# Attention over feature maps: values of the first half and the next batch's projections woven on TensorE

### What is the reference?

```python
qkv = jnp.einsum('oc,bchw->bohw', w_in, x) + b_in[None, :, None, None]
q, k, v = jnp.split(qkv, 3, axis=1)
scores = jnp.einsum('bchw,bcHW->bhwHW', q, k).reshape(b, h, w, h * w) / math.sqrt(c)
attn = jax.nn.softmax(scores, axis=-1).reshape(b, h, w, h, w)
h = jnp.einsum('bhwHW,bcHW->bchw', attn, v)
out = jnp.einsum('oc,bchw->bohw', w_out, h) + b_out[None, :, None, None]
return out + x
```

### Which lines change?

TensorE does one chunk of values of half 0 and then three projection tiles, four times over, where it did four chunks and then twelve tiles. So that the first tiles find their input, ScalarE rounds the first half of x within the second scores, and GpSimd splits it ahead of the residual and the sums. The order lists of ScalarE and VectorE (E exponential, R rounding, P projection tile, M subtraction of the maximum) are changed to fit.

```diff
-    ACT_ORDER = "E0 E1 R0 E2 R1 E3 P0 R2 P1 P2 P3 P4 R3"
-    DVE_ORDER = "M0 M1 M2 M3"
-
-    ACT_ORDER_FIRST = "P0 E0 P1 P2 E1 P3 R0 P4 P5 E2 P6 R1 P7 E3 P8 R2 P9 R3"
-    DVE_ORDER_FIRST = "M0 P0 M1 P1 P2 M2 P3 P4 P5 M3 P6 P7"
+    ACT_ORDER = "P0 P1 P2 E0 E1 R0 P3 P4 P5 R1 E2 E3 P6 R2 P7 P8 R3"
+    DVE_ORDER = "M0 M1 P0 P1 P2 M2 P3 P4 P5 M3 P6"
+
+    ACT_ORDER_FIRST = "P0 P1 P2 P3 P4 P5 E0 R0 E1 R1 P6 E2 P7 R2 P8 E3 R3"
+    DVE_ORDER_FIRST = "P0 P1 P2 P3 M0 P4 P5 M1 M2 P6 M3 P7"
...
                 for c in range(CHUNKS):
                     split_p(h, 0, c)
+                if not last:
+                    split_x(b + 1, 0)
                 if not first:
                     add_residual(b - 1, 1, 1 - par)
                 sum_chunk(h, 0, 1)
                 if not last:
-                    for th in range(HALVES):
-                        split_x(b + 1, th)
+                    split_x(b + 1, 1)
...
                     if kt < early + 2:
                         round_p(h, 0, CHUNKS - 2 + kt - early)
+                    if kt == early + 3 and not last:
+                        round_x(b + 1, 0)
                 if not last:
-                    for th in range(HALVES):
-                        round_x(b + 1, th)
+                    round_x(b + 1, 1)
...
-            def values(b, j, par):
+            def values(b, j, par, chunks=range(CHUNKS)):
 
                 h = HALVES * b + j
-                for kt in range(KT):
+                for kt in [CHUNK * c + k for c in chunks for k in range(CHUNK)]:
...
-                values(b, 0, par)
-                if not last:
-                    for t in range(PROJ):
-                        project(b + 1, 1 - par, t)
+                for c in range(CHUNKS):
+                    values(b, 0, par, [c])
+                    if not last:
+                        for t in range(c * PROJ // CHUNKS, (c + 1) * PROJ // CHUNKS):
+                            project(b + 1, 1 - par, t)
```

### What does the profiler show before the change?

The page is one execution under the profiler, slowest core; times in us unless marked ns, Lnnn a source line. Parts: engine busy times, 40 slices in busy tenths (PEclk is TensorE's granted clock), DMA queues, the critical chain, the costliest instruction groups (busy, mean ns, idle before and its releaser), DMA issues.

```text
span 1781.3 us, 27877 instructions
## 1 busy us (share of the span) xinstructions
PE 1768.8 (99%) x8506; PEld 1492.7 (84%) x8506; DVE 1382.3 (78%) x2582; ACT 1176.3 (66%) x1793; POOL 1439.9 (81%) x644
## 2 busy tenths in 40 slices
PE   9999999999999999999999999999999999999997
PEld 8788888888888888888888888888888888888886
DVE  5777877778777788777787777877778877778778
ACT  5676666676666666757667667666666666765764
POOL 1998777977779877789777797777987778877787
PEclk9999999999999999999999999999999999999999
DMA  2011111011110111010110101111011110011100
GB/s 74 11 38 48 47 35 47 12 47 47 47 36 24 35 47 47 35 37 21 47 47 35 47 12 47 47 36 46 13 46 47 47 35 28 31 47 47 35 24 36
DMA packets 36353, 68.51 MB, mean 38 GB/s; under 512 B 2800, under 2 KB 3184, under 8 KB 36336
## 3 DMA queue, kind: packets, MB, share of 16 engines
q1 hardware_dynamic: 35664, 68.30, 10.9%
q10 hardware_dynamic: 672, 0.00, 0.0%
HBM read 34.74 MB, written 33.55 MB: 38 GB/s over the span
## 4 chain that ended last, share of the span: by engine, by line
PE 96%; DVE 2%; POOL 1%; ACT 1%; issue 0%; DVEq 0%; POOLq 0%
PE ring L674 58%; PE pv L738 37%; POOL e_lo L282 1%; DVE s L533 0%; DVE mx L509 0%; PE pv L754 0%; ACT g_hi L365 0%; PE pv L747 0%; POOL x_lo L276 0%; POOL dsum L289 0%; ACT e_hi L393 0%; ACT s L386 0%; PE ring L779 0%; DVE m L482 0%; DVE den L518 0%
## 5 line engine op out<-in xcount | busy, mean ns | idle before, releaser
L282 POOL TENSOR_TENSOR e_lo<-s,e_hi 128x1024 fp32r<-128x1024 f32 x256 | 608.0, 2413 | 304.6 <-ACT e_hi L393 304.5
L379 ACT ACTIVATE s<-ring,sk 128x512 f32<-128x512 f32 x512 | 353.2, 691 | 260.1 <-PE ring L674 258.6
L386 ACT ACTIVATE s<-s 128x1024 f32<-128x1024 f32 x256 | 271.3, 1060 | 254.6 <-DVE s L533 250.3
L738 PE MATMUL pv<-e_hi,v_lo 128*128 128x512 f32 x1008 | 392.2, 389 | 1.4 <-POOL e_lo L282 1.4
L738 PE MATMUL pv<-e_hi,v_hi 128*128 128x512 f32 x1008 | 392.1, 389 | 0.0
L738 PE MATMUL pv<-e_lo,v_hi 128*128 128x512 f32 x1008 | 392.1, 389 | 0.0
L463 DVE TENSOR_TENSOR mx<-mx,s 128x512 f32<-128x512 f32 x384 | 267.9, 698 | 112.0 <-ACT s L379 106.3
L674 PE MATMUL ring<-x_hi,g_lo 128*128 128x512 f32 x1024 | 315.9, 390 | 0.0
L674 PE MATMUL ring<-x_lo,g_hi 128*128 128x512 f32 x1024 | 315.5, 389 | 0.0
L674 PE MATMUL ring<-x_hi,g_hi 128*128 128x512 f32 x1024 | 315.3, 389 | 0.0
L289 POOL TENSOR_TENSOR dsum<-dsum,s 128x1024 f32<-128x1024 f32 x126 | 304.1, 2413 | 13.6
(11 more groups left out here) (85 smaller groups left out, 2352.9 us busy)
## 6 DMA issues: line engine op xcount, KB each, us to landing
raw<-in_x SPq DMA_DIRECT2D x64, 512.0 KB, 4.5
out<-o SPq DMA_DIRECT2D x63, 512.0 KB, 2.8
win<-in_L_conv_w_in SPq DMA_DIRECT2D x1, 512.0 KB, 3.7
out<-o SPq DMA_DIRECT2D x2, 256.0 KB, 2.0
wout<-in_L_conv_w_out SPq DMA_DIRECT2D x1, 256.0 KB, 6.3
win<-in_L_conv_w_in SPq DMA_DIRECT2D x1, 256.0 KB, 6.5
bv_row<-in_L_conv_b_in SPq DMA_DIRECT2D x1, 128.0 KB, 7.0
bin<-in_L_conv_b_in ACTq DMA_DIRECT2D x1, 3.0 KB, 3.9
```

Source lines behind the costliest of these rows:

```text
L282: nc.gpsimd.tensor_tensor(e["lo"][:, part, :], s[j][:, part, :], e["hi"][:, part, :].bitcast(F32), ALU.subtract).then_inc(e_lo, 1)
L379: nc.scalar.activation(s[j][:, kt, :], ring[kt % RING][:], ACT.Identity, bias=sk[:, kt:kt + 1]).then_inc(scores_out, 1)
L386: nc.scalar.activation(s[j][:, part, :], s[j][:, part, :], ACT.Exp, scale=SCALE).then_inc(exp_done, 1)
L738: last = nc.tensor.matmul(pv[ob][:], v[par][a][:, kt, ob * P:(ob + 1) * P], e[m_][:, kt, :], start=(kt == 0 and i == 0), stop=(kt == KT - ...
```

### How fast was the old version?

| | before |
|---|---|
| time, median of three | 1782.98 us |
| profiled execution | 1783.11 us |
| span of its trace | 1781.3 us |
| TensorE (PE) busy | 1768.8 us, 99% |
| VectorE (DVE) busy | 1382.3 us, 78% |
| ScalarE (ACT) busy | 1176.3 us, 66% |
| GpSimd (POOL) busy | 1439.9 us, 81% |
| chain that ended last | PE 96% (L674 58%, L738 37%) |
| granted clock of TensorE | 0.998 of full |
| a middle batch: values of half 0 on PE | 816.69 to 827.57 us |
| the same batch: projections on PE | 827.57 to 838.93 us |

### What was expected?

TensorE was taken to bound the kernel nearly everywhere. First batch 4.4 us lost, returns 1.5 us lost, small waits 4.2 us won: +1.7 us, 1784.7 us, between 1781 and 1789 us.

### Did it help?

Run time stayed within half a per cent, up by 0.20%.

The changed kernel takes 1786.96 us (median of 20 runs, 1785.93 to 1788.8) against 1783.2 us before (1782.79 to 1785.86, 20 runs). The ratio is 1.0020, with a 95% interval of 1.0014 to 1.0026: it is slower by 3.8 us.

A forecast was written before the change was run, and what follows sets the result against it.

The forecast's parts named there:

- The wait of batch 0: First batch, before projection tile 0: TensorE stands 6.7 us for x_lo from GpSimd; 4.4 us stay at the next scores.
- the term of what is left behind the wait: First batch, after the wait: 3 x 2.72 us of values and 11.2 us of projections, next scores at 74.5 us.
- The small wait in the middle batches: Middle batches, fourth v tile waiting for second g tile's buffer: weaving removes about 0.14 us a batch, 4.2 us won.
- The returns from 258 to 512 columns: Middle batches, 512-column matmuls after a v tile: 0.02 to 0.03 us slower, two returns added per batch, 1.5 us lost.
- GpSimd ready in time in the middle batches: Middle batches: x_lo of the first half ready at about 816.9 us, wanted by tile 0 at 819.4, no new wait.
- The rival: Small wait comes back at other tiles and the saving fails: 1789 us; no chance of its own, slower given 30%.

### Why was the prediction right in its direction and low in its size?

The forecast was +1.7 us (1784.7 us, range 1781 to 1789); measured were 1786.96 us and +3.8 us. The ratio of 1.0020 (1.0014 to 1.0026) lies on the border between "within 0.2%", given 63%, and "slower", given 30%. The main cause of the slowdown is batch 0, which became 6.1 us longer (47.66 to 53.76 us) because TensorE stood for 6.25 us before the first projection tile, and then worked at a granted clock of 0.50 for most of the next two tiles. With only that batch woven the kernel took 1789.84 us (+6.4 us; 5.9 us by the spans of the traces), and with all woven but that batch 1780.41 us (-3.0 us).

- **The wait of batch 0** was held to be 6.7 us long, and to leave 4.4 us at the next scores, since GpSimd splits four chunks before x while TensorE has only one chunk to do. The wait was 6.25 us, and 4.4 us of the loss are its share: with the wait filled by 24 matmuls whose result is thrown away, so that the clock stayed up, batch 0 was still 52.89 us, 0.82 of which was filling beyond need. This step held.
- **The step that failed** is the term of what is left behind the wait: "3 x 2.72 us of values and 11.2 us of projections", counted at full pace. While TensorE stood, its granted clock fell to 0.50 (1.2 GHz), and the next twelve matmuls took 4.44 us instead of 2.72. The term was 1.7 us too small, and the loss of batch 0 was 6.1 us, not 4.4. With the wait filled, the same twelve matmuls took 2.72 us at a clock of 1.00. In the kernel before, the wait at this place was 0.62 us and the one at the first values 1.36 us, and neither was followed by a low clock; so no row of it gave a price for a long one. The Trainium skill states on its page "TensorE: Matmul & The Clock Gate", section "Part 1: The HAM clock gate (the "warmup" mystery)", that the array runs at half rate, 1.2 GHz, once it has been idle for some time, and gets back to 2.4 GHz after sustained work. The trace agrees: 0.50 granted, and 0.425 us from start to start of 512 columns. By its subsection "Wait — 56ns, not 53.3ns?" that distance is 426.7 ns when cold.
- **The small wait in the middle batches** was held to be 0.14 us each, won back by the weaving. It is 0.15 us: the kernel before, with only ScalarE's order changed so that the second g tile is emptied in time, needs 54.76 us a batch instead of 54.91.
- **The returns from 258 to 512 columns** were held to cost 0.05 us a batch. Weaving costs 54.80 - 54.76 = 0.04 us against the kernel before with that one list changed, and a chunk of values behind a v tile takes 2.75 us instead of 2.72; no run has the returns alone. Together the middle batches won 3.4 us, where 4.2 - 1.5 = 2.7 was forecast.
- **GpSimd ready in time in the middle batches.** It was: the first half of x was split at 823.72 us and its tile started at 826.26 us, and no woven middle batch shows a wait of TensorE.
- **The rival** for slower was that the saving would fail. It did not fail; the time moved toward its side for another reason, the clock. So that the time lies inside the range is in part luck: the upper end was set by this rival, and the clock's 1.7 us, which the sum left out, were partly offset by the 0.7 us that the middle batches won beyond the forecast.

The account of the traces is 6.1 - 3.4 = +2.7 us. Of the remaining 1.1 us of the measured 3.8, about 0.3 come from the mix of the two groups of times that both kernels have, as the higher one was met in 8 of 20 runs after and in 4 of 20 before. The other 0.8 us appear in the lower group alone (3.5 us between the medians, against 2.7 in the higher one), of which no execution after the change was traced: their cause is open.

### What carries over to other kernels?

In a pipeline whose steady state is dense, look at the first pass by itself: a new order can be free in every middle batch and still cost several us in the one batch whose neighbours are missing, and here the cure was to leave that batch in the old order. Price a wait of TensorE of several us with the matmuls behind it at the lower clock, not by its length alone. And before two stages are woven to remove a small wait, see which buffer ends it: moving one entry in ScalarE's order list of the kernel before won 4.1 us, more than the 3.0 us of the weaving with the first batch left plain.

### What did the runs show of the hardware?

A wait of 6.25 us brought TensorE's granted clock to 0.50, and the next matmuls of 512 columns ran at 0.425 us each instead of 0.227; the price was 1.7 us in one trace and 1.9 us in another, with the same wait. Waits of 1.36 us and, in the kernel with the 24 additional matmuls, 1.58 us in the same batch had no such effect: the granted clock stayed at 1.00. In one profiled execution the clock fell in the head of the program too (0.69 from 8 to 12 us and 0.88 from 12 to 16 us, against 1.00 in the other). Its first scores started 2.3 us later; 0.88 us of that were already lost at 8.54 us, with the granted clock still at 1.00 up to 9 us, so the recorded clock accounts for only a part. The Trainium skill says in the section "Part 1" of the page "TensorE: Matmul & The Clock Gate" that the point at which the clock changes depends on when work starts; the two prices and the two heads agree with that, though no run here moved the start on purpose.
